# Gated cross-attention and a routed feed-forward block: the context read a second time, laid out by features, in place of its transposes; wider tails and masks, and another order at the head and at the transition

## The chip, the cores and the metric

The kernel runs on one core of one Trainium2 chip. The metric is the device time of one execution in microseconds (us). The kernel before took 277.73 us (median of three runs, 277.7 to 281.08). The profiled execution took 277.73 us too; its span, from the first to the last instruction, is 275.7 us, so 2.0 us lie around the span.

## The reference, cut to what matters

There are B = 16 batches with Q = 100 queries each, K = 1444 keys, width D = 128, and E = 8 experts of width F = 512, of which every token uses two. All arrays are float32.

```python
# x (16,100,128), ctx_1024 (16,1444,128), mask (16,1444), 1.0 where a key is off
h   = layernorm(x)
att = einsum('bqd,od->bqo', h, w_input) + einsum('bqd,bkd->bqk', h * dot_scale, ctx_1024) - 1e30 * mask[:, None, :]
x   = x + tanh(g_xattn) * einsum('bqk,bkd->bqd', softmax(att), ctx_1024)
h   = layernorm(x)
probs = softmax(h @ W_router.T); gates, experts = top_k(probs, 2); gates /= gates.sum()
y   = sum over the two experts e:  gate_e * (silu(h @ Wg[e].T) * (h @ Wu[e].T)) @ Wd[e].T
x   = x + tanh(g_ffn) * y
```

## The kernel before, in words

The program is written out by hand, engine by engine: each engine's function lists its instructions in order, with semaphores between them. Nothing reorders them, so the order in the code is the order on the chip.

**Attention stage.** It goes over the 16 batches. The context of a batch arrives by keys (`load_ctx`, L341): 120 partitions with 12 consecutive keys each, 6,144 bytes a partition, and 4 keys more on partition 120. For the scores the context is wanted with the features on the partitions. So `transpose_ctx` (L1008, L1022) turns the 12 pieces on TensorE (PE) into PSUM, and ScalarE (ACT) copies two thirds and VectorE (DVE) one third of it to `ctxT` (`evict_ctxT`, L606 and L745), multiplying by `dot_scale` and adding `w_input` on the way. PE's `score` (L1046) then makes the 100 x 1444 scores in three products. DVE's `masked_max` (L782) adds the mask and takes the maximum of each row, ACT takes the exponential (L652), PE turns the probabilities (L1057), ACT copies them out (L616), and PE's `attend` (L1067) multiplies them with the context by keys. DVE adds the result to x (`residual`, L757); GpSimd (POOL) finishes the second layer norm and writes every token twice, once for each expert, into the DRAM tensor `slots` (`scatter`, L527), in the order of the experts. PE's `step(b)` runs: score of b, transposes of the probabilities of b-1, context transposes of b+1, attend of b-1.

The mask of a batch is a row of 1444 numbers, scaled by -1e30 and kept in DRAM; `load_mask` (L350) spreads it over 100 partitions. The first two batches take it by products with a selecting matrix instead (`add_mask`, L1032 and L1033). The weights of the experts arrive in 16 pieces of 128 partitions x 512 (`load_weights`, L354), and ACT and DVE split each into a rounded part and a rest. All these loads are issued by SyncE (SP), in one queue: for a batch the mask, one or two pieces of weights, and the context three batches ahead. The down weights (`load_down`, L358) follow behind the last context, and then the first row tiles.

**Feed-forward stage.** 32 tiles of 128 rows are read from `slots` (`load_rows`, L397). For a tile PE turns the rows (L1138), multiplies with gate and up weights (`gate_up`, L1148 to L1150), turns the product of ACT and DVE (L1159) and multiplies with the down weights (`down`, L1170); POOL scatters the 128 results to the DRAM tensor `results` (L583). The first 8 tiles come from the first ten batches, whose rows are placed early. The other 24 wait until all rows are placed, until the unused rows behind each expert's last one are cleared (`clear_tail`, L401, 128 rows for each expert, six on SP and two on ACT), and until the last `scatter` has landed.

**End.** Both results of every token are read back (L420, L422 and ACT's L725, L727), added (L976, L979) and stored (L425), with the 100 queries on the partitions.

Of the kernel before, what the change touches and what calls it, by code (L numbers as in the profile page):

```python
# [14 lines left out]
ALU = mybir.AluOpType  # L15
# [7 lines left out]
P = 128  # L23
# [3 lines left out]
RING = 4  # L27
YRING = 8
# [17 lines left out]
REGION = 1728  # L46
# [3 lines left out]
SP_TAILS = 6  # L50


def build(nc, x, ctx, mask, g_xattn, g_ffn, w_input, dot_scale, w_router, w_experts, out):
    Q, B, D = x.shape
    K = ctx.shape[1]
    E = w_router.shape[1]
# [21 lines left out]
    CUTS = 4  # L78
    CUT = B // CUTS
# [8 lines left out]
    with ExitStack() as stack:  # L88
# [23 lines left out]
        maskb = sb("maskb", [Q, 2, K])  # L112
        wi_col = sb("wi_col", [P, 1])
        ds_col = sb("ds_col", [P, 1])
        gates_in = sb("gates_in", [P, 2])
        tanh_g = sb("tanh_g", [P, 2])
        wr_sb = sb("wr_sb", [P, E])
        w_raw = sb("w_raw", [P, RING, WC])
# [3 lines left out]
        ctx_sb = sb("ctx_sb", [P, RING, CHUNKS, D])  # L122
        ctxT = sb("ctxT", [P, K])
# [24 lines left out]
        empty = sb("empty", [P, ROW])  # L148
# [59 lines left out]
        select = sb("select", [B, MASKED, Q], F32R)  # L208
        mask_hi = w_hi[0:B, 0:K]
        mask_lo = w_lo[0:B, 0:K]  # L210
# [8 lines left out]
        scale_loaded = sem("scale_loaded")  # L219
        small_loaded = sem("small_loaded")  # L220
        mask_raw = sem("mask_raw")
# [6 lines left out]
        ctx_loaded = [sem(f"ctx_loaded{s}") for s in range(RING)]  # L228
        w_loaded = [sem(f"w_loaded{s}") for s in range(RING)]
# [13 lines left out]
        rstd1_done = sem("rstd1_done")  # L243
        xn_done = sem("xn_done")
        qT_raw = sem("qT_raw")
        qT_done = sem("qT_done")
        ctxT_raw = sem("ctxT_raw")
        ctxT_act = sem("ctxT_act")
        ctxT_dve = sem("ctxT_dve")
# [53 lines left out]
        second_loaded = [sem(f"second_loaded{m}") for m in range(CUTS)]  # L303
        first_added = sem("first_added")
# [24 lines left out]
        def pairs(j, m):  # L329

            return results[j * TOKENS:(j + 1) * TOKENS, :].rearrange("(q b) d -> q b d", b=B)[:, m * CUT:(m + 1) * CUT, :]
# [5 lines left out]
        def _(sp):  # L337
            def load_x(g):
                b0, b1 = X_GROUPS[g]
                sp.dma_start(x_all[:, b0:b1, :], x[:, b0:b1, :]).then_inc(x_loaded[g], 16)  # L340

            def load_ctx(b):
                s = b % RING
# [4 lines left out]

            def load_mask(b):
                sp.dma_start(maskb[:, b % 2, :], mask_scaled[b, :].partition_broadcast(Q)).then_inc(mask_loaded[b % 2], 16)  # L350

            def load_weights(b):
                wait(sp, w_lo_done, b - RING + 1)
                sp.dma_start(w_raw[:, b % RING, :], w_experts[:, b * WC:(b + 1) * WC]).then_inc(w_loaded[b % RING], 16)  # L354
# [4 lines left out]

            load_x(0)  # L360
            sp.dma_start(mask_rows, mask).then_inc(mask_raw, 16)
            load_ctx(0)
            load_x(1)
            load_ctx(1)
            load_x(2)
            load_ctx(2)
            load_ctx(RING - 1)
            sp.wait_ge(mask_stored, 16)
            load_mask(MASKED)
            load_x(3)  # L370

            for b in range(1, B - 2):
                sp.wait_ge(scores_done, b + 1)
                load_mask(b + 2)
                for c in ROUNDED.get(b + 1, ()):
                    load_weights(c)
                if b + RING - 1 < B:
                    sp.wait_ge(attn_raw, b)
                    load_ctx(b + RING - 1)
                if b == 3:  # L380
                    sp.wait_ge(empty_done, 1)
                    sp.dma_start(slots[DUMMY:DUMMY + P, :], empty[:, :]).then_inc(empty_stored, 16)
# [4 lines left out]
            def load_rows(i, k):  # L387
                n = i * YRING + k
                if k == EARLY:
                    sp.wait_ge(late_ready, 1)  # L390
                    sp.wait_ge(tails_stored, 16 * E)
# [7 lines left out]
            def clear_tail(e):  # L399
                at = sp.value_load(tail_row[0:1, e:e + 1], min_val=0, max_val=DUMMY)  # L400
                sp.dma_start(slots[bass.ds(at, P), :], empty[:, :]).then_inc(tails_stored, 16)  # L401
# [3 lines left out]
            for n in range(LOOP):  # L405
                load_rows(0, n)
                if n == EARLY - 1:
                    sp.wait_ge(tails_ready, 1)
                    for e in range(SP_TAILS):
                        clear_tail(e)  # L410
# [8 lines left out]
            for m in range(0, CUTS, 2):  # L419
                sp.dma_start(first_sb[:, m * CUT:(m + 1) * CUT, :], pairs(0, m)).then_inc(first_loaded[m], 16)  # L420
            for m in range(0, CUTS, 2):
                sp.dma_start(second_sb[:, m * CUT:(m + 1) * CUT, :], pairs(1, m)).then_inc(second_loaded[m], 16)  # L422
            for m in range(CUTS):
                sp.wait_ge(second_added, m + 1)
                sp.dma_start(out[:, m * CUT:(m + 1) * CUT, :], x_all[:, m * CUT:(m + 1) * CUT, :]).then_inc(out_stored, 16)  # L425
            sp.wait_ge(out_stored, 16 * CUTS)
# [3 lines left out]
        def _(pool):  # L430
# [52 lines left out]
            def normalise1(b):  # L483
                s = b % 2
                pool.wait_ge(rstd1_done, b + 1)
                wait(pool, qT_raw, b - 1)
                pool.wait_ge(back1_done, b + 1)
# [53 lines left out]
            link(nc.gpsimd.memset(empty[:, :], 0.0))  # L541
            nc.gpsimd.memset(empty[:, D + 1:D + 2], float(4 * TOKENS)).then_inc(empty_done, 1)
# [3 lines left out]
            for b in range(B):  # L546
                if b >= 2:
# [4 lines left out]
                if b == B - 2:  # L552
                    pair_landed(0)
                if B - 2 <= b:
                    scatter(b - 4)
# [4 lines left out]
            pair_landed(1)  # L560
            scatter(12)
# [3 lines left out]
            scatter(13)  # L565
            root2(B - 1)
            normalise2(B - 1)
            last_gates()
            pair_landed(1)
# [683 lines left out]
```

## Time and profile before

| | |
|---|---|
| profiled execution | 277.73 us, span 275.7 us |
| attention stage | about 0 to 145 us; DVE's `masked_max` of the first batch starts at 16.9, of the last at 139.5 |
| first row tile turned on PE | 144.9 us |
| last row tile leaves PE | 255.9 us |
| results added, output stored | 260.5 to 275.7 us |
| granted clock of PE, mean | 0.951 |

The profile is read from the stages. A window of it gives, for a stretch of time, how long each engine was busy (with the count of instructions in brackets), PE's granted clock as a share of full speed, the mean busy share of the core's 16 DMA engines, and the rate at which they moved data. A matmul's own duration is longer than its part of PE's time, since matmuls overlap; busy time counts each moment once.

### The profile page before, as it was taken

The numbers are of one execution on the slowest core, as the hardware profiler recorded it, in microseconds if no ns is written. First come the engines' busy times: TensorE is split into PE (matmuls) and PEld (weight loads), VectorE is DVE, ScalarE is ACT, GpSimd is POOL, SyncE is SP. The second block draws the span as 40 slices with busy tenths as digits, with TensorE's granted clock in tenths as the row PEclk, the third lists the DMA queues.
The fourth block names the chain that finished last, engine by engine and source line by source line (L and its number), as shares of the span: only waits on it lengthen the run. The fifth ranks groups of instructions, "written<-read, shape, count | busy, mean of one in ns | idle before, by whom it ended". The sixth has DMA issues, their size and how long they took to land.

```text
span 275.7 us, 5798 instructions
## 1 busy us (share of the span) xinstructions
PE 240.6 (87%) x1614; PEld 196.2 (71%) x1615; DVE 144.2 (52%) x467; ACT 136.6 (50%) x302; POOL 112.2 (41%) x197
## 2 busy tenths in 40 slices
PE   6799999999999999999978699699999999998100
PEld 6557777887777887777868487589888788887100
DVE  3434666767686767787756358233333333432024
ACT  4445455775556776555745244246545545545000
POOL 3260531166644486436374644434233224233200
PEclk9989999999999999999999799899999999999755
DMA  5875786779797887876732003231112111000164
GB/s 136 233 195 141 194 215 196 189 186 241 209 252 204 212 227 205 207 222 184 289 69 52 20 12 88 58 89 48 50 40 56 43 38 38 29 21 29 35 221 120
DMA packets 17645, 36.49 MB, mean 132 GB/s; under 512 B 3692, under 2 KB 9460, under 8 KB 17620
## 3 DMA queue, kind: packets, MB, share of 16 engines
q1 hardware_dynamic: 13580, 31.36, 42.5%
q0 software_dynamic: 2560, 3.77, 4.5%
q10 hardware_dynamic: 1480, 1.05, 1.2%
q8 instruction: 13, 0.21, 0.3%
q14 instruction: 12, 0.10, 0.1%
HBM read 30.89 MB, written 5.27 MB: 131 GB/s over the span
## 4 chain that ended last, share of the span: by engine, by line
PE 73%; DMA 6%; issue 6%; DVE 6%; ACT 5%; POOL 2%; SPq 1%; POOLq 0%; ACTq 0%; DVEq 0%
PE psum L1067 14%; PE psum L1046 14%; PE psum L1170 9%; PE psum L1022 8%; PE psum L1148 6%; PE psum L1150 5%; PE psum L1149 5%; PE psum L1159 4%; DMA ctx_sb<-results 3%; PE psum L1057 2%; ACT probsT L616 2%; DMA results<-y_sb,dest 2%; ACT qT L611 1%; DMA x_all<-in_x 1%; PE psum L1138 1%
## 5 line engine op out<-in xcount | busy, mean ns | idle before, releaser
L583 POOL DMA_INDIRECT results<-y_sb,dest x32 | 30.7, 958 | 56.9 <-DVE dest L948 31.6
L1067 PE MATMUL psum<-ctx_sb,probsT 120*100 120x128 f32 (+1 forms) x384 | 47.8, 275 | 0.0
L959 DVE SCALAR_TENSOR_TENSOR scores<-probs,row_in,psum 128x512 f32<-128x512 f32 x32 | 23.9, 748 | 41.6 <-ACT probs L691 39.3
L1067 PEld LDWEIGHTS psum<-ctx_sb,probsT 120*100 120x100 f32 (+1 forms) x384 | 43.4, 167 | 0.3 <-issue 0.2
L1046 PE MATMUL psum<-ctxT,qT 128*100 128x512 f32 (+1 forms) x96 | 43.3, 588 | 0.0
L527 POOL DMA_INDIRECT slots<-pair_rows,slot_i x32 | 33.5, 1046 | 19.7 <-issue 7.9
L691 ACT ACTIVATE probs<-psum 128x512 f32<-128x512 f32 x32 | 19.1, 597 | 39.2 <-PE psum L1150 37.5
L1170 PE MATMUL psum<-w_down,hidT 128*128 x256 | 34.0, 276 | 0.8 <-ACT y_sb L706 0.6
L782 DVE CUSTOM_DVE_ANT_0 scores<-psum,maskb 100x1444 f32<-100x1444 f32 x16 | 26.6, 1661 | 13.4 <-PE psum L1046 13.4
L1170 PEld LDWEIGHTS psum<-w_down,hidT 128*128 128x128 f32 x256 | 31.1, 192 | 1.2 <-issue 1.2
L1148 PE MATMUL psum<-w_hi,rowT_hi 128*128 x64 | 29.4, 460 | 2.4 <-issue 0.9
L611 ACT ACTIVATE qT<-psum 128x100 f32<-128x100 f32 x16 | 4.1, 254 | 49.2 <-PE psum L1057 44.1
L1046 PEld LDWEIGHTS psum<-ctxT,qT 128*100 128x100 f32 x96 | 15.4, 170 | 18.2 <-issue 18.2
L1149 PE MATMUL psum<-w_lo,rowT_hi 128*128 x64 | 26.2, 409 | 0.0
L1150 PE MATMUL psum<-w_hi,rowT_lo 128*128 x64 | 26.1, 408 | 0.0
L450 POOL TENSOR_SCALAR var<-mv 100x1 f32<-100x1 f32 x16 | 3.6, 228 | 52.7 <-DVE mv L767 52.5
L1022 PE MATMUL psum<-identity,ctx_sb 120*128 120x120 f32 (+1 forms) x192 | 22.9, 269 | 2.4 <-issue 0.4
L652 ACT ACTIVATE probs<-scores,negmax 100x1444 f32<-100x1444 f32 x16 | 24.0, 1499 | 0.0
L1022 PEld LDWEIGHTS psum<-identity,ctx_sb 120*128 120x128 f32 (+1 forms) x192 | 19.7, 141 | 5.5 <-issue 5.4
L606 ACT ACTIVATE ctxT<-psum,wi_col,ds_col 128x484 f32<-128x484 f32 (+1 forms) x32 | 22.3, 747 | 0.7 <-PE psum L1022 0.7
L616 ACT ACTIVATE probsT<-psum 120x400 f32<-120x400 f32 (+1 forms) x48 | 20.7, 511 | 3.2 <-PE psum L1057 3.2
L1057 PEld LDWEIGHTS psum<-identity,probs 100*120 100x120 f32 (+1 forms) x192 | 18.7, 156 | 3.3 <-issue 3.3
(138 smaller groups left out, 370.6 us busy)
## 6 DMA issues: line engine op xcount, KB each, us to landing
ctx_sb<-in_ctx SPq DMA_DIRECT2D x16, 720.0 KB
maskb<-mask_scaled SPq DMA_DIRECT2D x14, 564.1 KB
w_raw<-in_w_experts SPq DMA_DIRECT2D x16, 256.0 KB, 5.7
row_in<-slots SPq DMA_DIRECT2D x32, 65.0 KB, 1.8
w_down<-in_w_experts SPq DMA_DIRECT2D x4, 512.0 KB
ctx_sb<-results SPq DMA_DIRECT2D x4, 200.0 KB
ctx_sb<-results ACTq DMA_DIRECT2D x4, 200.0 KB
out<-x_all SPq DMA_DIRECT2D x4, 200.0 KB
```

Of the source, the lines that this page charges most:

```text
L527: nc.gpsimd.indirect_dma_start(slots, bass.IndirectOffsetOnAxis(ap=slot_i[:, b, j:j + 1], axis=0), pair_rows[:, b, j, :], None).then_inc(s ...
L583: nc.gpsimd.indirect_dma_start(results, bass.IndirectOffsetOnAxis(ap=dest[:, s:s + 1], axis=0), y_sb[:, s, :], None).then_inc(y_stored[s], 16)
L616: nc.scalar.activation(probsT[0:n, g * GROUP:(g + 1) * GROUP, :], ring_ps[g][0:n, 0:GROUP * Q].rearrange("p (c q) -> p c q", c=GROUP), ACT ...
L782: nc.vector.tensor_tensor_reduce(out=scores[0:Q, :], in0=scores_ps[0:Q, 0:K], in1=maskb[:, b % 2 if b >= MASKED else 1, :], scale=1.0, sca ...
L1022: last = nc.tensor.transpose(ring_ps[g][:, at:at + rows[c]], ctx_sb[0:rows[c], s, c, :], identity[0:rows[c], 0:rows[c]])
L1046: last = nc.tensor.matmul(scores_ps[0:Q, n:n + m], qT[:, b % 2, :], ctxT[:, n:n + m], start=(b >= MASKED), stop=True)
L1057: last = nc.tensor.transpose(ring_ps[g][0:rows[c], at:at + Q], probs[0:Q, starts[c]:starts[c] + rows[c]], identity[0:Q, 0:Q])
L1067: last = nc.tensor.matmul(attn_ps[0:Q, 0:D], probsT[0:rows[c], c, :], ctx_sb[0:rows[c], b % RING, c, :], start=(c == 0), stop=(c == CHUNKS ...
L1148: nc.tensor.matmul(ps, rowT_hi[:, o, :], hi, start=True, stop=False)
L1149: nc.tensor.matmul(ps, rowT_hi[:, o, :], lo, start=False, stop=False)
L1150: last = nc.tensor.matmul(ps, rowT_lo[:, o, :], hi, start=False, stop=True)
L1170: last = nc.tensor.matmul(y_ps, hidT[:, o, c * P:(c + 1) * P], w_down[:, bass.ds(e * F + c * P, P)], start=(c == 0), stop=(c == FC - 1))
```

## The change

The context is loaded twice: by keys as before, and by features from a second, transposed copy of the same input, which is laid out before the launch (`ctx_cols`; `load_cols`, L374 after). So there are no context transposes and no `evict_ctxT`; the scale goes onto the turned queries in `copy_qT`, and the `w_input` term, a number for each query, goes into the exponent's bias (`weigh_input` and two small operations behind `masked_max`). The rings change: three contexts by keys (four before), three by features, three pieces of weights (four before). `copy_qT` of the next batch moves behind the first part of `attend` on PE, and behind the copies of the probabilities on ACT.

Masks are spread over 112 partitions (100 before). The first two masks come as 512-wide pieces on few partitions, so that one product a piece is enough. The head is reordered: the small inputs come in one load, the mask product of the first batch goes ahead of everything, and the mask for DRAM is scaled later. At the transition the routing of batch 13 moves behind the last score. Tails are cleared after 14 batches: 384 rows for each expert, three on each of 128 partitions, all on SP; POOL's last two scatters wait for them. The tables for the last 24 tiles are spread over four tiles. At the end 96 of the 100 queries go as before, and the last four go by two loads on POOL and one store on ACT.

```diff
-SP_TAILS = 6
+CTX_RING = 3; W_RING = 3; COL_RING = 3; TAIL_ROWS = 384
...
+    MAIN = Q // 16 * 16          # 96
+    WIDE = (Q + 15) // 16 * 16   # 112
...
+            def load_cols(b):
+                sp.dma_start(ctxT[:, b % COL_RING, :], ctx_cols[b, :, :]).then_inc(col_loaded[b % COL_RING], 16)
             def load_mask(b):
-                sp.dma_start(maskb[:, b % 2, :], mask_scaled[b, :].partition_broadcast(Q)).then_inc(mask_loaded[b % 2], 16)
+                sp.dma_start(maskb[:, b % 2, :], mask_scaled[b, :].partition_broadcast(WIDE)).then_inc(mask_loaded[b % 2], 16)
...
             for b in range(1, B - 2):
+                if b + COL_RING < B:
+                    sp.wait_ge(scores_raw, b + 1)
+                    load_cols(b + COL_RING)
                 sp.wait_ge(scores_done, b + 1)
                 load_mask(b + 2)
                 for c in ROUNDED.get(b + 1, ()):
                     load_weights(c)
-                if b + RING - 1 < B:
-                    sp.wait_ge(attn_raw, b)
-                    load_ctx(b + RING - 1)
+                sp.wait_ge(attn_raw, b)
+                load_ctx(b + 2)
...
             def clear_tail(e):
-                sp.dma_start(slots[bass.ds(at, P), :], empty[:, :]).then_inc(tails_stored, 16)
+                sp.dma_start(slots[bass.ds(at, TAIL_ROWS), :].rearrange("(p r) d -> p r d", r=SPREAD),
+                             empty[:, :, :]).then_inc(tails_stored, 16)
...
-                sp.dma_start(first_sb[:, m * CUT:(m + 1) * CUT, :], pairs(0, m)).then_inc(first_loaded[m], 16)
+                sp.dma_start(first_sb[0:MAIN, m * CUT:(m + 1) * CUT, :], pairs(0, m)).then_inc(first_loaded[m], 16)
...
             last_gates()
+            pool.wait_ge(tails_stored, 16 * E)
             pair_landed(1)
             scatter(14)
...
             def copy_qT(b):
-                nc.scalar.activation(qT[:, b % 2, :], ring_ps[0][:, GROUP * Q:GROUP * Q + Q], ACT.Copy).then_inc(qT_done, 1)
+                nc.scalar.activation(qT[:, b % 2, :], ring_ps[0][:, GROUP * Q:GROUP * Q + Q],
+                                     ACT.Identity, scale=ds_col).then_inc(qT_done, 1)
...
+            def weigh_input(b):
+                dve.wait_ge(xn_done, b + 1)
+                nc.vector.tensor_tensor_reduce(out=weighed[:, :], in0=xn[:, s, :], in1=wi_rows[:, :], scale=1.0, scalar=0.0,
+                                               op0=ALU.mult, op1=ALU.add, accum_out=input_dot[:, s:s + 1]).then_inc(input_dot_done, 1)
...
-                nc.vector.tensor_scalar(negmax[:, s], rowmax[:, s], -1.0, None, ALU.mult).then_inc(negmax_done, 1)
+                nc.vector.tensor_scalar(above[:, s], rowmax[:, s], input_dot[:, s], None, ALU.add).then_inc(above_done, 1)
+                dve.wait_ge(above_done, b + 1)
+                nc.vector.tensor_tensor(negmax[:, s], input_dot[:, s], above[:, s], ALU.subtract).then_inc(negmax_done, 1)
...
-            def transpose_ctx(b):
...
             def score(b):
-                pe.wait_ge(ctxT_act, 2 * b + 2)
-                pe.wait_ge(ctxT_dve, b + 1)
+                pe.wait_ge(col_loaded[b % COL_RING], 16 * (b // COL_RING + 1))
...
             pe.wait_ge(scores_done, B)
             transpose_rows(0, 0, first_rowT_ps)
-            transpose_probs(B - 1, False)
-            ranks(LAST - 1)
+            transpose_xn2(B - 3)
+            transpose_probs(B - 1)
+            route(B - 3)
```

The order of PE's instructions, one batch of the attention stage, from the score to the next score. Before:

```order
L1046 MATMUL psum<-ctxT,qT 100x512 x2
L1046 MATMUL psum<-ctxT,qT 100x420
L1004 MATMUL psum<-identity,xn 128x100
L1057 MATMUL psum<-identity,probs 121x100 x4
L1057 MATMUL psum<-identity,probs 120x100 x8
L1022 MATMUL psum<-identity,ctx_sb 128x121 x4
L1022 MATMUL psum<-identity,ctx_sb 128x120 x8
L1075 MATMUL psum<-identity,pair_rows 128x100
L1067 MATMUL psum<-ctx_sb,probsT 100x128 x4
L1081 MATMUL psum<-wr_sb,xn2T 100x8
L1067 MATMUL psum<-ctx_sb,probsT 100x128 x8
```

and in the change, where L1075 is the score, L1084 the probabilities, L1095 `attend` and L1054 the turned queries:

```order
L1075 MATMUL psum<-ctxT,qT 100x512 x2
L1075 MATMUL psum<-ctxT,qT 100x420
L1084 MATMUL psum<-identity,probs 121x100 x4
L1084 MATMUL psum<-identity,probs 120x100 x8
L1103 MATMUL psum<-identity,pair_rows 128x100
L1095 MATMUL psum<-ctx_sb,probsT 100x128 x4
L1054 MATMUL psum<-identity,xn 128x100
L1109 MATMUL psum<-small,xn2T 100x8
L1095 MATMUL psum<-ctx_sb,probsT 100x128 x8
```

The twelve context transposes are gone, and the queries of the next batch are turned behind the first four products of `attend`.

SP's queue, two batches in the middle of the attention stage. Before:

```order
L350 DMA maskb<-mask_scaled 100x1444
L354 DMA w_raw<-in_w_experts 128x512 x2
L344 DMA ctx_sb<-in_ctx 120x1536
L346 DMA ctx_sb<-in_ctx 1x512
L350 DMA maskb<-mask_scaled 100x1444
L354 DMA w_raw<-in_w_experts 128x512
L344 DMA ctx_sb<-in_ctx 120x1536
L346 DMA ctx_sb<-in_ctx 1x512
```

and in the change:

```order
L374 DMA ctxT<-in_ctx_cols 128x1444
L377 DMA maskb<-mask_scaled 112x1444
L381 DMA w_raw<-in_w_experts 128x512 x2
L368 DMA ctx_sb<-in_ctx 120x1536
L370 DMA ctx_sb<-in_ctx 1x512
L374 DMA ctxT<-in_ctx_cols 128x1444
L377 DMA maskb<-mask_scaled 112x1444
L381 DMA w_raw<-in_w_experts 128x512
L368 DMA ctx_sb<-in_ctx 120x1536
L370 DMA ctx_sb<-in_ctx 1x512
```

Each batch has one transfer more, 128 partitions x 1444 numbers, and its mask covers 112 partitions; the order of the rest is kept.

## Rows read from the trace of the kernel before

**Rows 1.** The page: span, PE's busy time, and DMA's busy tenths in 40 slices.

```profile
span 275.7 us, 5798 instructions
PE 240.6 (87%) x1614; PEld 196.2 (71%) x1615; DVE 144.2 (52%) x467; ACT 136.6 (50%) x302; POOL 112.2 (41%) x197
...
DMA  5875786779797887876732003231112111000164
```

**Rows 2.** Windows by stage: head, thirteen batches, transition; the columns stand in the first row.

```profile
core 0: us, PE busy (x) PEld busy (x) DVE busy (x) ACT busy (x) POOL busy (x), PEclk, DMA share, GB/s
0.00:16.90 16.90, 12.99 (x52) 8.80 (x53) 5.33 (x13) 5.86 (x9) 7.12 (x39) 0.90 0.78 193
...
31.60:139.50 107.90, 106.03 (x782) 84.64 (x782) 78.98 (x273) 67.02 (x139) 53.93 (x91) 1.00 0.77 211
...
151.50:181.00 29.50, 23.72 (x130) 19.34 (x131) 12.94 (x53) 10.77 (x28) 14.94 (x23) 0.88 0.19 51
```

**Rows 3.** The same window of thirteen batches, context transposes (L1022) alone.

```profile
31.60:139.50 107.90, 18.55 (x156) 16.02 (x156) 1.00 0.77 211
```

**Rows 4.** Windows of the attention stage in which one kind of load is moving.

```profile
72.90:74.90 2.00, 1.86 (x20) 1.69 (x20) 1.83 (x3) 1.58 (x5) 1.66 (x3) 1.00 0.89 201
...
84.30:85.70 1.40, 1.40 (x16) 1.40 (x15) 1.19 (x8) 1.40 (x3) 0.80 (x2) 1.00 0.62 195
...
131.00:135.00 4.00, 3.86 (x41) 3.69 (x40) 2.79 (x7) 3.75 (x8) 2.67 (x3) 1.00 1.02 403
```

**Rows 5.** Timeline of SP's queue: start, duration, line, transfer; issues ahead of Rows 4.

```profile
70.38 0.33 SPq L344 DMA_DIRECT2D ctx_sb<-in_ctx  x1
...
82.81 0.28 SPq L350 DMA_DIRECT2D maskb<-mask_scaled  x1
...
126.03 2.74 SPq L358 DMA_DIRECT2D w_down<-in_w_experts  x4
```

**Rows 6.** The page's DMA queues and issues: packets, MB, share; then KB of one, us to landing.

```profile
q0 software_dynamic: 2560, 3.77, 4.5%
...
ctx_sb<-in_ctx SPq DMA_DIRECT2D x16, 720.0 KB
maskb<-mask_scaled SPq DMA_DIRECT2D x14, 564.1 KB
...
row_in<-slots SPq DMA_DIRECT2D x32, 65.0 KB, 1.8
w_down<-in_w_experts SPq DMA_DIRECT2D x4, 512.0 KB
```

**Rows 7.** Groups by line on DVE: busy us, mean ns; then idle before.

```profile
L745 DVE TENSOR_SCALAR ctxT<-psum,ds_col,wi_col 128x480 f32<-128x480 f32 x16 | 12.4, 775 | 10.0 <-PE psum L1022 10.0
...
L757 DVE SCALAR_TENSOR_TENSOR x_all<-psum,gain,x_all 100x128 f32<-100x128 f32 x16 | 5.6, 350 | 3.8 <-PE psum L1067 3.1 <-issue 0.3
```

**Rows 8.** Timeline of PE: first score, first row tile, and tiles 7 to 10.

```profile
12.35 4.36 PE L1046 MATMUL psum<-ctxT,qT 128*100 128x512 f32 x6
...
144.89 0.27 PE L1138 MATMUL psum<-identity,row_in 128*128 128x128 f32 x1
...
171.69 0.50 PE L1148 MATMUL psum<-w_hi,rowT_hi 128*128 x1
...
176.66 0.33 PE L1138 MATMUL psum<-identity,row_in 128*128 128x128 f32 x1 [1.97 <-DMA row_in<-slots]
177.50 0.79 PE L1148 MATMUL psum<-w_hi,rowT_hi 128*128 x1 [0.51 <-issue]
...
181.64 0.48 PE L1148 MATMUL psum<-w_hi,rowT_hi 128*128 x1
...
184.48 0.48 PE L1148 MATMUL psum<-w_hi,rowT_hi 128*128 x1
```

**Rows 9.** The chain of waits at the end: start, duration, what.

```profile
257.42 2.23 DMA results<-y_sb,dest
260.47 7.05 DMA ctx_sb<-results
267.54 0.69 DVE x_all L979
```

More of the change, by code:

```diff
@@ L27 @@
 RING = 4
+CTX_RING = 3
+W_RING = 3
+COL_RING = 3
 YRING = 8
@@ L45 @@
 EARLY = 8
-REGION = 1728
+REGION = 1792
 MASKED = 2
@@ L78, in build @@
     CUTS = 4
+    MAIN = Q // 16 * 16
+    WIDE = (Q + 15) // 16 * 16
+    PIECES = 3
+    PIECE = mask.shape[1] // PIECES
+    LOW = 32
+    assert PIECE == 512 and K <= PIECES * PIECE and MASKED * PIECES <= LOW
+    SPREAD = TAIL_ROWS // P
+    assert TAIL_ROWS >= (TOKENS - PARTS[-2][1] * Q) + P - 1 and PARTS[-2][1] * Q + TAIL_ROWS <= REGION
     CUT = B // CUTS
@@ L111, in build @@
         x_all = sb("x_all", [Q, B, D])
[L112 to L115, printed above, removed]
+        maskb = sb("maskb", [WIDE, 2, K])
+        small = sb("small", [P, 3 + E])
+        ds_col, gates_in, wr_sb = small[:, 0:1], small[:, 1:3], small[:, 3:3 + E]
+        wi_rows = sb("wi_rows", [Q, D])
+        weighed = sb("weighed", [Q, D])
+        input_dot = sb("input_dot", [Q, 2])
+        above = sb("above", [Q, 2])
         tanh_g = sb("tanh_g", [P, 2])
-        wr_sb = sb("wr_sb", [P, E])
-        w_raw = sb("w_raw", [P, RING, WC])
+        w_raw = sb("w_raw", [P, W_RING, WC])
         w_hi = sb("w_hi", [P, DOWN], F32R)
@@ L303, in build @@
         second_loaded = [sem(f"second_loaded{m}") for m in range(CUTS)]
+        rest_loaded = [sem(f"rest_loaded{j}") for j in range(2)]
         first_added = sem("first_added")
@@ L408, in _ @@
                     sp.wait_ge(tails_ready, 1)
-                    for e in range(SP_TAILS):
+                    for e in range(E):
                         clear_tail(e)
@@ L781, in masked_max @@
                 apart(dve)
-                nc.vector.tensor_tensor_reduce(out=scores[0:Q, :], in0=scores_ps[0:Q, 0:K], in1=maskb[:, b % 2 if b >= MASKED else 1, :],
+                nc.vector.tensor_tensor_reduce(out=scores[0:Q, :], in0=scores_ps[0:Q, 0:K], in1=maskb[0:Q, b % 2 if b >= MASKED else 1, :],
                                                scale=1.0, scalar=LOWEST, op0=ALU.add, op1=ALU.max,
@@ L876, in tile_tables, with tile_rows @@
                 link(nc.vector.tensor_scalar(tile_expert[:, t0:t0 + nt], tile_sum[:, 0:nt], float(E - 1), None, ALU.min))
+            def tile_rows(late):
+                nt = LATE if late else EARLY
+                t0 = EARLY if late else 0
                 link(nc.vector.tensor_tensor(moved[:, 0:nt, :], reached[:, 0:nt, :],
@@ L895, in step @@
                 if b + 1 < B:
-                    evict_ctxT(b + 1)
+                    weigh_input(b + 1)
                 if 4 <= b and b % 2 == 0:
```

348 lines of the change are left out of this document (171 added, 177 removed).

## The prediction, made before the changed kernel was run

> **What bounds the kernel now.** I sum against the profiled execution, 277.73 us (span 275.7 us and 2.0 around it), which is also the median of the three runs.
>
> The page comes first: PE is busy for 87% of the span, and DMA's busy tenths stand at 5 to 9 for the first half and at 1 to 3 behind it [rows 1]. Two resources are heavy at once in the attention stage, so I read that stage by windows. Thirteen batches, 31.60 to 139.50, take 107.9 us, 8.30 us a batch, and PE is busy for 106.03 us of them, 98%, at full clock [rows 2]. PE bounds the stage. DMA's share there is 0.77 at 211 GB/s [rows 2]; it moves under PE, with little room. So each microsecond taken from PE counts until DMA has no more room, and this change takes work from PE and gives work to DMA. The forecast is a race between two bills for a batch.
>
> **PE's bill after.** The twelve context transposes go: 18.55 us of PE time in the same window [rows 3]. Nothing else on PE changes in number there. (106.03 − 18.55) / 13 = 6.73, with the idle time kept, (107.9 − 106.03) / 13 = 0.14, makes 6.87 us a batch. If PE stays the bound, a batch gains 1.43 us.
>
> **DMA's bill after.** A load's price is read where it moves nearly alone [rows 4], behind its issue [rows 5]. A context by keys moves at 201 GB/s with a share of 0.89; a mask at 195 GB/s with a share of 0.62; a piece of the down weights, on 128 partitions, at 403 GB/s with a share of 1.02. So rate depends on the kind of load. For a batch:
> - Context by keys, unchanged: 739,328 bytes / 201 = 3.68 us.
> - Context by features, new: 128 x 5,776 bytes = 739,328. No row shows it. The nearest is the load on the same 128 partitions, 403 GB/s: 1.83 us, taken. The other end is the same bytes by keys, 3.68 us.
> - Mask, 112 x 5,776 = 646,912 bytes. The engines that it kept busy ran at 195 / 0.62 = 315 GB/s for all sixteen. If 112 partitions go to all sixteen as 128 do, it takes 2.05 us, taken, since share and rate of the 100-partition row fall short together. If its rate stays 195, it takes 3.32 us.
> - Weights: sixteen pieces of 262,144 bytes, on 128 partitions, over 13 batches: 0.80 us.
> - POOL's scatters: 4.5% of 275.7 us for 64 scatters [rows 6, 1], 0.19 us each, two a batch: 0.39 us.
>
> The sum is 8.75 us. With the mask at its dear end it is 10.0; with all loads at 403 GB/s it is 1.83 + 1.83 + 1.61 + 0.80 + 0.39 = 6.47. The same bill before: 3.68 + 577,600 / 195 = 2.96, + 0.80 + 0.39 = 7.83 us, less than PE's 8.30, which is why DMA was hidden. After it, 8.75 is more than PE's 6.87. I forecast that **DMA becomes the bound, near the period that PE gave before**, so that the gain on PE is used up.
>
> On how many engines a load uses, the Trainium skill ("DMA: Bandwidth & Descriptors", section "Why a DMA increments its semaphore by 16 and not by 1") gives the largest divisor up to 16 of the partitions: 10 for 100, 15 for 120, 16 for 112 and 128. The shares 0.62, 0.89 and 1.02 agree.
>
> **The stage.** When DMA bounds it, its end is the whole bill up to the first row tile, which stands behind all contexts and the down weights in SP's queue: start 2.0 (the first slice of 6.9 us is half idle [rows 1]; I count the larger part of that as start) + contexts by features 16 x 1.83 = 29.3 + by keys 16 x 3.68 = 58.9 + masks 14 x 2.05 = 28.7 + weights 16 x 0.65 = 10.4 + x, 819,200 bytes / 195 = 4.2 + about 20 scatters by then, 3.9 + small masks 0.5 = 137.9 us. The down weights, 2.1 MB / 403, bring 5.2, the row tile's landing 1.8 [rows 6]: 144.9. Before, the first row tile was turned at 144.89 [rows 8]. So this term is **0**. I add **+3** because queues with different loads do not pack: thirteen batches that were short of nothing but PE had 0.77, and even one context alone has 0.89.
>
> The head, then, gains nothing by itself: its first score stands at 12.35 [rows 8], in a window at 0.90 clock [rows 2], and the loads behind it run on whatever PE does. For the same reason these cost nothing: DVE's loss of `evict_ctxT` (775 ns a batch) against `weigh_input` (priced by L757 on as many elements, 350 ns) and one more operation on a column [rows 7]; DVE has 78.98 of 107.9 us [rows 2], and ACT loses two copies. `copy_qT` moves behind the probabilities' copies on ACT, and what is queued behind it, the exponential, waits a little for PE's first part of `attend`; PE has slack to wait in. On SP the new wait for the raw score stands ahead of the mask's own wait for the finished score, which ends later, so no load is held by it. The context by keys is issued two batches ahead instead of three, but it is used a batch later (by `attend` alone). If DMA does not bind, that cover is gone and the head pays, below.
>
> **Transition.** At tile 8 before, PE turned the row after 1.97 us of waiting for it; from product to product 177.50 − 171.69 = 5.81 us, against 184.48 − 181.64 = 2.84 for a regular tile, so 2.97 us are lost [rows 8]. The tails now clear after 14 batches, ahead of the last scatters. But POOL's last two batches wait for all eight, which carry three times the rows. I take **−2**; the ends are −3 and +2 (a landing of 2.23 us of a DRAM write [rows 9] put in front of the scatters). Routing and tables spread out: of 29.5 us in the window 151.50 to 181.00 PE is busy for 23.72 at clock 0.88 [rows 2]; some of its 5.8 idle us besides the 2.97 goes: **−1.5** (0 to −2.8).
>
> **End.** The results' loads take 7.05 us in the chain, on 100 partitions, ten of sixteen engines' worth by the mask's share [rows 9, 4]. On 96 like 128 they could take 10/16 of that, −2.6; POOL's two extra loads land within a write's 2.23 us [rows 9], beside them. I take **−2** (0 to −2.6).
>
> Sum: 277.73 + 0 + 3 − 2 − 1.5 − 2 = **275 us**.
>
> **Rivals.**
> *PE stays the bound.* If the 201 GB/s of the context by keys comes from waiting in pairs of lanes that other loads can fill, mixed loads run nearer 403, and the bill, 6.47 us, is under PE's 6.87. For it: 403 has been seen. Against: in the fullest stretches of before, with loads of all kinds, DMA does not hold share 1 [rows 1]. Then thirteen batches give −18.6, the first two −2.9; the head gives −6.3, since the first score needs only its context by features, at 2.0 + 1.83 + a landing of 2.23 [rows 9] = 6.1 instead of 12.35 [rows 8]; transition and end −5.5: **244 us**. Between this and the forecast lies all that a rate between 250 and 403 gives.
>
> By the Trainium skill ("DMA: Bandwidth & Descriptors", section "Bandwidth") a load of 1 MiB to 128 partitions runs at 341 GB/s. By that the 39.8 MB up to the first row tile would take an estimated 116.8 us, the first row tile would stand near 125, and with the other terms the kernel would take about 255 us. The trace has 201 for the context by keys and 403 for the down weights, one below the rule and one above.
>
> *The mask is bound at its source (slower).* All partitions read one row of 5,776 bytes in DRAM. If 195 GB/s is what that gives, whatever the engines, a mask takes 3.32 us, 1.27 more, and 12 partitions of it are wasted. 14 x 1.27 = 17.8: **293 us**. It decides from (283.3 − 275) / 14 + 2.05 = 2.64 us a mask on. For it: the one row of a mask alone shows 195 and nothing else binds there [rows 4]. Against: its engines' share is 0.62, so six of sixteen were idle, which by itself explains the rate. A milder form has the same sign: the context by features as slow as by keys adds 1.85 a batch. PE waiting 2 us in each batch may also run at a lower clock: after its 1.97 us wait products took 0.79 instead of 0.48 to 0.50 us [rows 8].
>
> **Numbers.** Forecast, DMA bound near the bill (266 to 284): 0.50. PE bound, or partly (244 to 267): 0.24. Mask or contexts dearer (284 to 298): 0.26. A run tells 2% from no change, 272.2 to 283.3. Of the forecast 0.14 lies below that, 0.35 in it and 0.01 above; of the slower case 0.01 lies within. So faster 0.38, same 0.36, slower 0.26. The range leaves out 0.12 of the fast end and 0.07 of the slow: 258 to 291.
>
> **What would show it.** Right: in the attention stage DMA's share near 0.95 or more and about 280 GB/s, PE's share there near 0.8, with waits of `score` on `ctxT` loads or of `masked_max` on `maskb` loads, starts of `masked_max` 8 to 9 us apart, and the first row tile at 143 to 150 us. Wrong: starts of `masked_max` 6.9 us apart with PE at 98%, the first row tile near 120 (the first rival); or a mask's window at 195 GB/s with a lower share than before (the second). At the transition the product-to-product time at tile 8 near 3 to 4 us instead of 5.81, and at the end first loads of about 5 us, would confirm the small terms; a POOL waiting for tails ahead of its last scatters, with the 24 tiles late, would refute the third.

## The result: 319.16 us, slower by an eighth

The changed kernel took 319.16 us (median of 12 runs, 310.67 to 324.0), the kernel before 280.12 us beside it (median of 12). The ratio is 1.123, with an interval of 1.114 to 1.133. Ratios, here and below, compare the faster runs of each kernel (of the changed kernel those at 310.67, 314.93 and 315.27), while times and differences in us are medians of all runs, so that by the ratios a gain over the changed kernel comes out 3 to 5 us smaller. I had forecast 275 us and a range up to 291. The time lies above even the slower rival's 293.

The profiled execution took 320.83 us. From its page, the span, PE and the slices of DMA, to hold against [rows 1]:

```profile
span 319.0 us, 5386 instructions
PE 234.0 (73%) x1406; PEld 191.6 (60%) x1407; DVE 140.7 (44%) x499; ACT 117.3 (37%) x270; POOL 112.5 (35%) x199
...
DMA  6979999999999999999999743312221111100363
GB/s 202 239 211 262 237 234 244 249 214 255 240 219 212 216 211 213 229 209 206 217 184 223 257 103 123 107 29 67 70 57 43 50 43 42 33 24 18 91 141 103
```

Two windows of the attention stage, to hold against [rows 2]:

```profile
core 0: us, PE busy (x) PEld busy (x) DVE busy (x) ACT busy (x) POOL busy (x), PEclk, DMA share, GB/s
...
50.00:100.00 50.00, 32.70 (x200) 26.17 (x198) 26.23 (x98) 18.05 (x39) 19.22 (x32) 0.83 1.02 235
100.00:150.00 50.00, 33.63 (x190) 27.32 (x189) 23.01 (x85) 16.75 (x36) 17.87 (x31) 0.77 1.01 214
```

DMA is full through these windows and yet moves only 214 to 235 GB/s; before it moved 211 at a share of 0.77. PE falls from 98% to 66%, and its granted clock from 1.00 to 0.83 and 0.77, means over the two levels 1.0 and 0.5. The batches show it on DVE's timeline (start, duration, line), where this instruction ends `masked_max` of batches 3, 7, 8 and 11, counted from 0:

```profile
43.73 0.08 DVE L806 DVE_READ_ACCUMULATOR2_ANT rowmax<- 100x1 f32 x1
...
85.38 0.08 DVE L806 DVE_READ_ACCUMULATOR2_ANT rowmax<- 100x1 f32 x1
99.17 0.08 DVE L806 DVE_READ_ACCUMULATOR2_ANT rowmax<- 100x1 f32 x1
...
135.97 0.07 DVE L806 DVE_READ_ACCUMULATOR2_ANT rowmax<- 100x1 f32 x1
```

(85.38 − 43.73) / 4 = 10.4 us a batch, then (135.97 − 99.17) / 3 = 12.3. I had 8.75. From batch 3 to batch 15, which ends at 186.3, the mean is 11.9. What the engines wait for is a load, by the view of waits (waiting, for what, us in total, times, longest):

```profile
ACT w_hi L662 <- DMA w_raw<-in_w_experts: 71.5, 15, 11.2
```

The weights stand behind features and mask in SP's queue. They are late because the queue is, and ACT, which works in order, holds the batch for them: on the page this load alone makes 40% of the chain of work that ended last.

PE's timeline at the first row tile, tiles 7 and 8, and the last, to hold against [rows 8]:

```profile
188.54 0.30 PE L1155 MATMUL psum<-identity,row_in 128*128 128x128 f32 x1
...
211.68 0.27 PE L1155 MATMUL psum<-identity,row_in 128*128 128x128 f32 x1
218.55 0.33 PE L1155 MATMUL psum<-identity,row_in 128*128 128x128 f32 x1 [1.94 <-DMA row_in<-slots]
...
287.01 0.27 PE L1155 MATMUL psum<-identity,row_in 128*128 128x128 f32 x1
```

The sum closes. Of 319.0 − 275.7 = 43.3 us in span, the first row tile is later by 188.54 − 144.89 = 43.65. The row tiles take 98.47 us from first to last instead of 101.32 (246.21 was the last before): −2.85. From there to the end it is 31.99 instead of 29.49: +2.5.

So the place is certain from the profile: the load queue, ahead of the first row tile. The cause is not, since every kind of load had become slower. The trace's packets of 6,144 bytes in SP's queue took a mean of 431 ns (403 before), those of 5,776 took 388 (310; masks alone before, masks and features here), those of 2,048, the weights above all, 154 (119). ("Features" and "keys" stand for the context's two loads, by features on 128 partitions and by keys on 120.)

### The profile page after: what moved, and what is told of

Same layout as the page of the kernel before. It is cut to its first block, busy times and chain, and to the rows that moved or that the text cites. A ratio compares the mean times of both kernels' runs of the same rounds, so it can differ in the third digit from the quotient of the medians.

```text
span 319.0 us, 5386 instructions
## 1 busy us (share of the span) xinstructions
PE 234.0 (73%) x1406; PEld 191.6 (60%) x1407; DVE 140.7 (44%) x499; ACT 117.3 (37%) x270; POOL 112.5 (35%) x199
## 4 chain that ended last, share of the span: by engine, by line
DMA 47%; PE 37%; DVE 7%; issue 4%; ACT 2%; SPq 1%; POOL 0%; DVEq 0%; ACTq 0%; POOLq 0%
DMA w_raw<-in_w_experts 40%; PE psum L1187 8%; PE psum L1165 5%; PE psum L1166 4%; PE psum L1167 4%; PE psum L1095 4%; PE psum L1176 4%; DVE scores L806 3%; PE psum L1075 3%; DMA w_down<-in_mask 3%; DMA ctx_sb<-results 3%; PE psum L1155 1%; ACT w_hi L662 1%; PE psum L1084 1%; DVE x_all L1026 1%
## 5 line engine op out<-in xcount | busy, mean ns | idle before, releaser
L1095 PE MATMUL psum<-ctx_sb,probsT 120*100 120x128 f32 (+1 forms) x384 | 62.4, 327 | 9.1 <-ACT probsT L651 9.1
L1095 PEld LDWEIGHTS psum<-ctx_sb,probsT 120*100 120x100 f32 (+1 forms) x384 | 57.2, 211 | 10.3 <-issue 10.2
L1075 PE MATMUL psum<-ctxT,qT 128*100 128x512 f32 (+1 forms) x96 | 43.3, 588 | 1.0 <-ACT qT L645 1.0
L1187 PE MATMUL psum<-w_down,hidT 128*128 x256 | 35.2, 282 | 2.3 <-ACT hidT L722 0.9
L662 ACT ACTIVATE w_hi<-w_raw 128x512 fp32r<-128x512 f32 x16 | 10.1, 628 | 71.5 <-DMA w_raw<-in_w_experts 71.5
L1187 PEld LDWEIGHTS psum<-w_down,hidT 128*128 128x128 f32 x256 | 31.9, 196 | 3.0 <-issue 3.0
L796 DVE TENSOR_TENSOR w_lo<-w_raw,w_hi 128x512 fp32r<-128x512 f32 x16 | 11.2, 703 | 47.9 <-ACT w_hi L662 47.5
L1120 PE MATMUL psum<-chosen,before 100*100 100x24 f32 x16 | 3.6, 307 | 37.7 <-DVE rowmax L806 37.7
L1165 PE MATMUL psum<-w_hi,rowT_hi 128*128 x64 | 28.6, 447 | 1.2 <-DVE scores L998 0.6
L1075 PEld LDWEIGHTS psum<-ctxT,qT 128*100 128x100 f32 x96 | 15.8, 175 | 19.7 <-issue 18.1
L1120 PEld LDWEIGHTS psum<-chosen,before 100*100 100x100 f32 x16 | 3.0, 241 | 38.8 <-issue 38.7
L1084 PEld LDWEIGHTS psum<-identity,probs 100*120 100x120 f32 (+1 forms) x192 | 19.8, 155 | 5.3 <-issue 5.3
```

What stands on the lines that cost most here:

```text
L1075: last = nc.tensor.matmul(scores_ps[0:Q, n:n + m], qT[:, b % 2, :], ctxT[:, b % COL_RING, n:n + m], start=(b >= MASKED), stop=True)
L1084: last = nc.tensor.transpose(ring_ps[g][0:rows[c], at:at + Q], probs[0:Q, starts[c]:starts[c] + rows[c]], identity[0:Q, 0:Q])
L1095: last = nc.tensor.matmul(attn_ps[0:Q, 0:D], probsT[0:rows[c], c, :], ctx_sb[0:rows[c], b % CTX_RING, c, :], start=(c == 0), stop=(c == CH ...
L1165: nc.tensor.matmul(ps, rowT_hi[:, o, :], hi, start=True, stop=False)
L1187: last = nc.tensor.matmul(y_ps, hidT[:, o, c * P:(c + 1) * P], w_down[:, bass.ds(e * F + c * P, P)], start=(c == 0), stop=(c == FC - 1))
```

## The experiments

**Four theories, one kernel each.** The mask read from 16 copies of its row, since one row might bound it at the source:

```diff
-    mask_scaled = nc.dram_tensor("mask_scaled", [B, K], F32).ap()
+    mask_scaled = nc.dram_tensor("mask_scaled", [COPIES, B, K], F32).ap()
...
-                sp.dma_start(maskb[:, b % 2, :], mask_scaled[b, :].partition_broadcast(WIDE)).then_inc(mask_loaded[b % 2], 16)
+                sp.dma_start(maskb[:, b % 2, :], mask_scaled[:, b, :].unsqueeze(1).broadcast_to([COPIES, WIDE // COPIES, K])).then_inc(mask_loaded[b % 2], 16)
...
```

> The changed kernel takes 319 us and its DMA share is 1.01 at 225 GB/s. Here each mask is read from 16 copies of its row in DRAM, one for every sixteenth of the partitions, instead of from one row. Source theory: 16 engines that read one row get about 205 GB/s together (450 ns a packet of 5,776 bytes), so a mask holds all of them for 3.2 us; from 16 rows a packet takes 230 to 270 ns, a mask 1.7 us, 14 x 1.5 = 21 us less, about 4 us of that lost to writing the copies: 300 to 305 us. Rival, a cap of about 225 GB/s on whatever is moved in a mix: packets stay at 400 or more, 319 to 325 us.

Measured: 330.12 us (ratio 1.181, 1.171 to 1.191). That is above both figures. The packets of 5,776 bytes, masks and features together, stayed at 378 ns, where masks at 230 to 270 would have brought them near 300. The source theory, my second rival, falls. The copies only cost, and that early: `masked_max` of batch 3 ends at 54.1 instead of 43.8, the first row tile is turned at 197.28 instead of 188.54.

The rows of the context by keys moved apart in DRAM:

```diff
+CTX_PAD = 20
...
+        "ctx": np.pad(a["ctx_1024"][:, :K // CHUNKS * CHUNKS].reshape(-1, K // CHUNKS, CHUNKS * a["ctx_1024"].shape[2]),
+                      ((0, 0), (0, 0), (0, CTX_PAD))),
...
```

> The rows of the context by keys lie 6,224 bytes apart in DRAM instead of 6,144, same bytes and same destination. If the 431 ns of its packets comes from where the rows lie in DRAM (engines 8 rows, 49,152 bytes, apart), they fall to about 250 ns, 16 x 1.3 = 21 us less: about 298 us. If it comes from the destination or from a cap on the mix, nothing changes: 319 us, packets 430 ns.

Measured: 320.78 us, packets of 6,144 bytes at 419 ns. Rows 80 bytes further apart change nothing; no other place was tried.

The mask on 100 partitions again:

```diff
-                sp.dma_start(maskb[:, b % 2, :], mask_scaled[b, :].partition_broadcast(WIDE)).then_inc(mask_loaded[b % 2], 16)
+                sp.dma_start(maskb[0:Q, b % 2, :], mask_scaled[b, :].partition_broadcast(Q)).then_inc(mask_loaded[b % 2], 16)
```

> Masks on 100 partitions again, as before the change. Source theory: ten engines are held for 10 packets of 310 ns, 3.1 us, as long as sixteen were held for 7 of 450 ns; the ten stay the bound, 314 to 322 us. Rival, the width is the fault (sixteen engines crowd one row, the other six could work on): 14 x 1.1 = 15 us less, about 304 us.

Measured: 318.68 us. From 100 to 112 partitions nothing was lost or won. The number came as the source theory had it, but for a reason that the other kernels refute.

Without 13 of the 16 added loads:

```diff
...
-                if b + COL_RING < B:
-                    sp.wait_ge(scores_raw, b + 1)
-                    load_cols(b + COL_RING)
...
```

> The context by features is loaded for the first three batches alone; the scores of the others are made from those. This leaves out 13 of the 16 added loads. Volume theory: each of them costs 2.0 to 2.6 us of a full queue, 26 to 34 us less: 285 to 293 us. Rival, the rings of three and the order of the weights, whose late pieces ACT waits for (71 us), hold the batch: still above 305 us.

Measured: 275.48 us, 43.7 less than the changed kernel, more than any theory had. That is 3.4 us for each load, 739,328 / 3.4 = 217 GB/s, where I had priced it at 403 (3.0 us and 248 by the ratios). Without the loads DMA is still full, share 1.00 at 231 GB/s from 30 to 130 us, so the price is that of a full queue. It is the added loads, then, and not the rings or the order of the weights; and a load on 128 partitions pays about the rate of its neighbours. That it is not a matter of bytes the next kernel shows.

**The partitions of a load.** What was left: loads on 128 partitions ran at 403 GB/s [rows 4], those on 120 and 100 at about 200, and from 112 nothing had been seen alone. So both other large loads were put on 128 partitions, padding included:

```diff
-    WIDE = (Q + 15) // 16 * 16
+    WIDE = P
...
-                sp.dma_start(ctx_sb[0:full, s, :, :],
-                             ctx[b, 0:full * CHUNKS, :].rearrange("(p c) d -> p c d", c=CHUNKS)).then_inc(ctx_loaded[s], 16)
-                sp.dma_start(ctx_sb[full:full + 1, s, 0:extra, :],
-                             ctx[b, full * CHUNKS:K, :].rearrange("(p c) d -> p c d", p=1)).then_inc(ctx_loaded[s], 16)
+                sp.dma_start(ctx_sb[:, s, :, :], ctx[b, :, :].rearrange("p (c d) -> p c d", c=CHUNKS)).then_inc(ctx_loaded[s], 16)
...
```

> The changed kernel with both other large loads on 128 partitions like the context by features: the context by keys as 128 rows of 12 keys (rows 121 to 127 are padding, in one load instead of two), the mask on 128. 2.05 MB more are moved in all. Partition theory: a load on 128 partitions gives each DMA engine partitions of its own port into the on-chip memory; one on 120, 112 or 100 makes engines meet there, and slows the others too. Then packets of 6,144 and 5,776 bytes take about 240 ns instead of 431 and 388, a batch's bill is 2.0 + 2.0 + 1.8 + 0.8 + 0.4 = 7.0 us, and PE and DMA are about equal: 245 to 262 us. Rival, a cap of 225 GB/s on any mix of loads: 2.05 MB more cost 9 us, 325 to 330 us.

Measured: 266.31 us, ratio to the kernel before 0.951 (0.947 to 0.956), with 2.05 MB more to move. The packets took 258 ns (6,144 bytes), 257 (5,776) and 104 (2,048). So less time with more bytes: a fixed cap on the mix, the rival, falls. I had 245 to 262. Each half alone, and the same on the kernel before:

> The context by keys alone on 128 partitions, the mask left on 112. Partition theory: 16 x 1.5 = 24 us less, 290 to 298 us, and packets of 6,144 bytes at 250 to 320 ns, since the masks still disturb them. Cap on the mix: 3 us more, 322 us.

> The mask alone on 128 partitions, the context by keys left on 120. Partition theory: 14 x 1.3 = 18 us less, about 300 us. Source theory in its last form (one row read by all): 14 x 92 KB more at 205 GB/s, 6 us more, 325 us. Cap on the mix: the same 325 us.

> The kernel before with context and mask on 128 partitions. PE bounds its batches, so the loads matter little: 268 to 279 us by the partition theory, with DMA's share in the attention stage down from 0.77 to about 0.5. By the cap on the mix, 2.05 MB more under PE: 278 to 282 us, share 0.8.

Measured: context by keys alone 281.16 us (ratio 1.000, 0.994 to 1.005), mask alone 298.5 (1.065, 1.058 to 1.073), the kernel before 279.17 (1.000, 0.997 to 1.003). The context gives 38 us, more than the 24 that I had and more than its own packets: 1,920 packets of 431 ns became 2,048 of 280 ns, 16 us less over sixteen engines; the packets of 5,776 bytes fell with them, from 388 to 301. The mask gives 20.7, the two together 53. One thing is not separated here: the edit of the context also drops its second load, of 4 keys on one partition, and no run leaves out that load alone. The programs below have no such load and show the effect of 120 partitions without it. Before the change the same edit is worth nothing, since PE hides the loads. (Its share fell less than I expected, to 0.73.) The same hundred microseconds of the changed kernel, of the version on 128, and of the kernel before with that edit, as windows with the columns above; each fence is one kernel, in this order:

```profile
30.00:130.00 100.00, 66.77 (x381) 54.16 (x380) 47.00 (x185) 32.37 (x70) 32.46 (x58) 0.78 1.02 229
```

```profile
30.00:130.00 100.00, 85.68 (x586) 66.56 (x585) 73.69 (x293) 49.79 (x108) 50.79 (x85) 0.97 0.96 354
```

```profile
30.00:130.00 100.00, 98.28 (x720) 78.00 (x719) 72.31 (x247) 61.97 (x128) 51.06 (x89) 1.00 0.73 232
```

How much work is done in the same time is seen in the counts: PE's instructions go from 381 to 586 when the loads' rate goes from 229 to 354 GB/s.

**The prices by themselves.** A program that only loads:

```diff
...
+            for n in (128, 120, 112, 100, 96, 64):
+                for i in range(NBUF):
+                    keys(i, n)
+                land()
...
```

> Loads alone, no computing (the output is zeros): four of a kind queued together, then waited for, one kind after the other. Rows of 6,144 bytes of the context on 128, 120, 112, 100, 96 and 64 partitions; contexts by features on 128; one row of 5,776 bytes spread over 128, 112 and 100; then contexts by features in turn with contexts by keys on 120 and on 128, and in turn with the row on 112 and on 128. Partition theory: 128 partitions about 400 GB/s, whatever is read; 120, 112, 100, 96 and 64 between 190 and 230; in turn with 120 or 112 the features' packets slow down too and the whole moves at 220 to 280, in turn with 128 at 400. Source theory for the row: 205 GB/s on 128 partitions as well. Theory that only other work on the chip slows loads: 400 times the share of engines everywhere (375 on 120, 400 on 112 and 96).

Its windows, one for each kind, in the order of the text (columns: us, DVE, POOL, clock, DMA share, GB/s; each window has the first packet and the landing in it). The first six are keys on 128, 120, 112, 100, 96 and 64 partitions, then come features, the row on 128, 112 and 100, and the four pairs:

```profile
1.70:10.30 8.60, 1.29 (x1) 0.00 (x0) 1.00 0.94 366
11.60:25.70 14.10, 0.00 (x0) 0.00 (x0) 1.00 0.90 209
27.10:37.80 10.70, 0.00 (x0) 0.00 (x0) 1.00 0.91 257
39.10:51.10 12.00, 0.00 (x0) 0.00 (x0) 1.00 0.60 205
52.50:62.10 9.60, 0.00 (x0) 0.00 (x0) 1.00 0.96 246
64.00:72.30 8.30, 0.00 (x0) 0.00 (x0) 1.00 0.92 190
73.80:82.10 8.30, 0.00 (x0) 0.00 (x0) 1.00 0.90 356
83.30:92.40 9.10, 0.00 (x0) 0.00 (x0) 1.00 0.88 325
93.90:102.60 8.70, 0.00 (x0) 0.00 (x0) 1.00 0.88 297
104.00:115.40 11.40, 0.00 (x0) 0.00 (x0) 1.00 0.57 203
116.90:140.70 23.80, 0.00 (x0) 0.00 (x0) 1.00 0.93 248
142.10:157.90 15.80, 0.00 (x0) 0.00 (x0) 1.00 0.95 386
159.10:178.10 19.00, 0.00 (x0) 0.00 (x0) 1.00 0.96 292
179.40:195.90 16.50, 0.00 (x0) 0.00 (x0) 1.00 0.93 358
```

Rows of 6,144 bytes of the same tensor move at 366 GB/s on 128 partitions and at 209 on 120, 257 on 112, 205 on 100, 246 on 96, 190 on 64 (I had 190 to 230 for all five, so 112 and 96 are better than that). The share says that engines are busy all the same, except on 100. One row spread over 128 reaches 325, so the source does not hold it at 205. Features in turn with keys move at 248 (120) or 386 (128). The count of partitions is not all of it: on the same 112 the one row moves at 297 and rows of keys at 257, and no run says why.

On that the Trainium skill ("SBUF — State Buffer", section "Door 1: The DMA port swizzle") says that on-chip memory has 16 ports for DMA, 8 partitions each, that partitions 0 to 63 reach only half of them, and "DMA: Bandwidth & Descriptors", section "The descriptor swizzle", that in a load on 128 partitions each engine writes one port. The trace agrees where it can: 190 on 64, about half of 366. Which partitions an engine gets at 120 or 112 is in no trace here; that engines meet at ports there is argued, not shown.

Then the mix of a batch in the kernel's order:

> Loads alone again, no computing (the output is zeros): five batches of the changed kernel's loads queued in its order (features, mask row, one piece of weights, keys), in six mixes. Alone, a load took 2.04 us by features, 3.49 by keys on 120 and 2.12 on 128, 2.14 for a row on 112, 2.27 on 128, 2.83 on 100, and weights at 84 ns a packet 0.67. If these prices add, five batches of features, row on 112, weights and keys on 120 take 41.7 us; the changed kernel's batches took near 10.8 us with scatters. If loads on 112 and 120 partitions slow every load in the queue beyond their own price, 49 to 54 us, and packets of weights take about 150 instead of 84 ns. All on 128: 33 to 36 us either way. Row on 112 with keys on 128: 34.9 by the sum, 38 to 42 if they slow each other; row on 128 with keys on 120: 42.4 by the sum. As before the change (row on 100, weights, keys on 120, no features): 35.0 by the sum. If the extra 2 us of a batch come from the computing engines or the scatters, all six come out at their sums.

In order: features, row on 112 and keys on 120 as in the change; all on 128; features, row on 100 and keys on 120; the same without features, as before the change; row on 112 with keys on 128; row on 128 with keys on 120. The windows of this program and the next begin about 1 us behind the first packet, so their rates are 1 to 3% off; the times below go from first to last packet.

```profile
2.60:48.80 46.20, 0.39 (x1) 0.00 (x0) 1.00 0.96 254
50.40:82.80 32.40, 0.00 (x0) 0.00 (x0) 1.00 0.97 385
84.40:134.90 50.50, 0.00 (x0) 0.00 (x0) 1.00 0.87 226
136.60:174.90 38.30, 0.00 (x0) 0.00 (x0) 1.00 0.83 204
176.70:213.70 37.00, 0.00 (x0) 0.00 (x0) 1.00 0.99 325
215.30:257.00 41.70, 0.00 (x0) 0.00 (x0) 1.00 0.95 295
```

Five batches as in the change take 46.4 us by their packets, 9.3 each, between the sum (41.7) and what I expected of loads that slow each other. The weights took 139 ns, so they do slow; all on 128 they took 93, and five batches 32.6 us, less than the sum of 35.5. Only row on 128 with keys on 120 came at its sum (41.9 against 42.4); the remaining three took 2.3 to 5.5 us more than theirs.

> Five batches of the changed kernel's loads (features, mask row on 112, weights, keys on 120), in segments: with nothing beside them (46.4 us in the run before this one), with two scatters of 100 rows by POOL in each batch, the same on 128 partitions with scatters, then the first mix with VectorE and ScalarE working on 100 x 1444 numbers without pause, and with both. No output is computed. Scatter theory: 3 to 8 us more for five batches with scatters (0.6 to 1.6 a batch, where I had 0.39), and none from the engines. Engine theory: 5 us more beside VectorE and ScalarE, 2 us at most from scatters. On 128 with scatters 33 to 36 us either way.

```profile
2.80:49.30 46.50, 7.35 (x2) 0.00 (x0) 0.00 (x0) 1.00 0.96 251
51.10:98.30 47.20, 0.00 (x0) 0.00 (x0) 8.94 (x10) 1.00 0.97 259
100.50:134.20 33.70, 0.26 (x1) 0.29 (x1) 8.88 (x9) 1.00 0.97 380
135.90:189.70 53.80, 48.16 (x30) 41.74 (x31) 0.00 (x0) 1.00 0.93 217
191.40:238.10 46.70, 45.77 (x28) 40.30 (x29) 13.63 (x10) 1.00 0.98 262
```

(Here ACT's column stands between DVE's and POOL's.) The segments are in the order of the text. They decide nothing: beside DVE and ACT the mix took 54 us, beside those and the scatters 47. So neither theory holds. The mix on 112 and 120 took 9.3 to 10.8 us a batch in these segments, each seen once, and no run shows by what rule. The upper end reaches the kernel's 10.4 of the first batches. What makes 12.3 of the later ones stays open.

**The end, and what bounds the better version.** Both results read on 100 partitions again, without loads on POOL, on top of the version on 128:

```diff
...
-            nc.gpsimd.dma_start(first_sb[MAIN:Q, :, :], last_pairs(0)).then_inc(rest_loaded[0], 16)
-            nc.gpsimd.dma_start(second_sb[MAIN:Q, :, :], last_pairs(1)).then_inc(rest_loaded[1], 16)
...
```

> The kernel with context and mask on 128 partitions (266.3 us), its end undone: all 100 queries of both results read by SP and ACT and stored by SP, no loads on POOL. In the changed kernel the first add waited 9.5 us from the issue of the loads, 4.6 before. If POOL's two loads are what it waits for: 2 to 4 us less, 262.5 to 264.5 us. If reading on 96 instead of 100 partitions is the gain I forecast, and something else is late: 2 us more, 268 us.

Measured: 264.91 us, ratio 0.942 (0.936 to 0.947), 2.7 us less by the ratios. The timelines of the end, of the changed kernel and then of this one, with the first loads and the first add:

```profile
300.04 0.81 SPq L456 DMA_DIRECT2D ctx_sb<-results  x2
...
309.51 0.69 DVE L1023 TENSOR_TENSOR x_all<-x_all,ctx_sb 100x512 f32<-100x512 f32 x1 [16.68 <-DMA ctx_sb<-results]
```

```profile
246.97 0.69 SPq L453 DMA_DIRECT2D ctx_sb<-results  x2
...
251.45 0.69 DVE L1013 TENSOR_TENSOR x_all<-x_all,ctx_sb 100x512 f32<-100x512 f32 x1 [11.69 <-DMA ctx_sb<-results]
```

From issue to first add it is 9.47 us with POOL's loads and 4.48 without. Not all of that is gained: without them the second add waits 3.08 us for its load, and from the first issue to the end of the last add it is 15.15 us with them and 13.14 without.

Last, that version with masks in bfloat16, half their bytes:

```diff
...
-        maskb = sb("maskb", [WIDE, 2, K])
+        maskb = sb("maskb", [WIDE, 2, K], BF16)
...
```

> The kernel of end_100 (264.9 us) with the masks in DRAM and on chip in bfloat16, half the bytes: a mask takes 0.9 instead of 1.8 us of the queue. This asks what is left of DMA as a bound once all large loads have 128 partitions. If DMA, whose share is 0.91 to 1.01 in 30 to 120 us, still sets the batch (7.3 to 7.9 us instead of PE's 6.87): 13 x 0.5 to 0.9 = 6 to 12 us less, 253 to 259 us. If PE's own work and its waits for POOL and DVE set it (PE is busy 27.6 of 30 us): at most 2 us less, 262 to 266 us, with DMA's share down to 0.8.

Measured: 263.43 us, ratio 0.939 (0.931 to 0.947), not to be told from the 0.942 before it. Its window shows share 0.87, no longer full, and PE at 88.72 of 100, where it had 89.18 at a share of 0.95 with the full masks; below are PE's longest waits in the same window (waiting, for what, us in total, times, longest):

```profile
30.00:130.00 100.00, 88.72 (x604) 68.48 (x603) 74.35 (x291) 50.72 (x109) 50.94 (x86) 0.98 0.87 306
```

```profile
PE psum L1112 <- DVE rowmax L801: 5.8, 6, 1.3
PE psum L1095 <- POOL pair_rows L531: 4.3, 5, 1.9
```

Half the bytes of a mask bought nothing clear, so DMA no longer set the batch there; PE with its waits for DVE and POOL does.

## Why the prediction was wrong

- **PE's bill** was right as far as it goes: in the version on 128 PE is busy 85.68 of 100 us in batches of 7.8 on average, 0.857 x 7.8 = 6.7 a batch, as I had it for its work.
- **DMA becomes the bound**: right. It was the right race, and DMA lost it. But the signs that I named were of a milder loss: DMA at 229 GB/s instead of 280, PE at 66% instead of about 80, and the wait that held the batch was ACT's for the weights, not that of `score` or `masked_max`.
- **DMA's bill** is the step that failed, in three terms. "Context by features: 1.83 us, taken" was the price of a load on 128 partitions among its like; in this queue the load cost 3.4 (3.0 by the ratios), near the other end that I named, 3.68. "Mask: 2.05, taken" assumed that sixteen busy engines bring sixteen engines' rate; putting the mask on 128 alone gave back 20.7 us, 1.5 a batch. The third is that prices add, for which I allowed 3 us in all: 8.34 by the probes' prices, 9.3 in the mix, 10.4 to 12.3 in the kernel, there with scatters and some batches' second piece of weights. My bound from above, 10.0, had only one dear end at a time; with features and mask both at their dear ends it would have been 11.9, the mean that was measured, though not the 12.3 of the later batches.
- **The stage**: the first row tile at 188.54 instead of 144.9 + 3. All of the miss lies here.
- **First rival** (PE stays the bound, 244): its condition, mixed loads near 403, was false for these loads, and comes near true with all on 128 partitions (354 to 398). There the time was 266, later 263: waits for POOL and DVE took what DMA gave back. The estimate of 255 us beside this rival has the same flaw, one rate for loads of every kind.
- **Second rival** (mask bound at its source, 293): right side, wrong mechanism. One row gave 325 GB/s on 128, and 16 copies gave nothing. Its milder form, features as slow as keys, had the size nearly right, but by luck: alone features move at 356 GB/s, and they are slow only in this queue.
- **Pricing by engines**: the count of engines agreed with every share, and so I took the share for the rate. Shares of 0.90 to 0.96 stand beside 190 to 257 GB/s in the probe: a busy engine is not a fast one.
- **Head**: `masked_max` of the first batch ended at 12.5 instead of about 18, and it bought nothing, as I had it: batch 3's ended at 43.8, against 41.5 before.
- **Transition**, −3.5 forecast: −2.85 measured, near by luck, and not at tile 8. There the wait stayed (1.94 against 1.97), and from product to product it took 6.92 us (214.51 to 221.43), more than the 5.81 of before. No wait of POOL for the tails shows ahead of its last scatters. What was won lies in the first eight tiles, 23.14 us (188.54 to 211.68) instead of 26.53 (144.89 to 171.42), with PE idle for 1.7 instead of 3.9 us and a granted clock of 1.00 instead of 0.94. On 128 partitions it was gone again: 133.82 to 236.28 is 102.5.
- **End**, −2 forecast: +2.5. I put POOL's loads "beside them"; the first add waits for them.

## What to carry to other kernels

Read a load's price as rate by partition count, not by busy engines: a share above 0.9 stood beside little more than half the rate, and padding to 128 partitions made more bytes move in less time. Before taking work from the bounding engine and giving it to the transfers, price the whole queue in its own mix; one kind of load slows the others in the queue. The order of two edits matters: padding was worth nothing before this change and 53 us after it (48 by the ratios).

## What was not expected of the hardware

Loads on 112 or 96 partitions keep sixteen engines busy (share 0.91 and 0.96) at 257 and 246 GB/s, against 366 on 128. Packets of a load on 128 partitions slow down when queued among loads on 120 and 112 (weights from 93 to 139 ns in the mix without computing). Two small loads of four partitions (32 KB) issued by POOL landed 7.0 us after issue (median of the two, the later one about 8), when the large ones beside them (192 KB) needed 5.6 on SP's queue and 6.2 on ACT's.
